# Gated attention on eight cores: the 519 steps of the program given to the engines in another order

**Trace summary.** The page is one execution under the profiler, slowest core; times in us unless marked ns, Lnnn a source line. Parts: engine busy times, 40 slices in busy tenths (PEclk is TensorE's granted clock), DMA queues, the critical chain, the costliest instruction groups (busy, mean ns, idle before and its releaser), DMA issues.

```text
span 147.6 us, 3002 instructions; the slowest of 8 cores (143.2 to 147.6 us)
## 1 busy us (share of the span) xinstructions
PE 129.6 (88%) x998; PEld 75.9 (51%) x998; DVE 104.1 (71%) x224; ACT 95.7 (65%) x252; POOL 91.1 (62%) x94
## 2 busy tenths in 40 slices
PE   6749998998767897699999999999999999959960
PEld 2322234856545684257853445676555666835550
DVE  2620989996999997973325799956699963785263
ACT  4010499985669776796785787579966599920620
POOL 6531499999999484950066989964999900452010
PEclk9999999999999999999999999999999999995998
DMA  4999899700003000000000060000010000000000
GB/s 90 140 215 275 205 284 316 190 12 0 0 2 71 5 0 0 4 0 0 4 0 0 4 140 7 0 0 0 4 36 0 0 4 2 0 22 0 0 0 20
DMA packets 4847, 7.58 MB, mean 51 GB/s; under 512 B 672, under 2 KB 2720, under 8 KB 4832
## 3 DMA queue, kind: packets, MB, share of 16 engines
q1 hardware_dynamic: 4832, 7.39, 20.7%
HBM read 5.82 MB, written 0.13 MB: 40 GB/s over the span
## 4 chain that ended last, share of the span: by engine, by line
PE 45%; POOL 18%; issue 14%; DVE 13%; DMA 6%; ACT 1%; SPq 1%; POOLq 1%; DVEq 0%
PE psV L991 7%; PE psS L976 6%; POOL rot L535 6%; DMA wqkv_sb<-in_wqkv 6%; PE psX L1193 4%; POOL rn L497 4%; PE psY L1095 3%; PE psX L1051 3%; PE psX L1056 2%; PE psX L1203 2%; POOL table L516 2%; PE psY L1081 2%; PE psY L1115 2%; PE psY L1101 1%; POOL k_rn L497 1%
## 5 line engine op out<-in xcount | busy, mean ns | idle before, releaser
L527 POOL TENSOR_TENSOR pool_sum<-pool_sum,p 128x512 f32<-128x512 f32 x16 | 21.6, 1350 | 12.3 <-ACT p L584 10.6
L535 POOL TENSOR_TENSOR rot<-raw,table 128x256 f32<-128x256 f32 x22 | 21.4, 995 | 4.6 <-ACT raw L599 4.1
L497 POOL TENSOR_TENSOR rn<-ss,neg_half 128x8 f32<-128x8 f32 x11 | 19.4, 1771 | 3.1 <-DVE ss L817 3.0
L584 ACT ACTIVATE p<-psS 128x512 f32<-128x512 f32 x32 | 18.2, 605 | 3.0 <-PE psS L976 2.7
L991 PE MATMUL psV<-p,a_values 128*64 128x256 f32 x128 | 19.2, 423 | 0.0
L976 PE MATMUL psS<-qT,kT 128*128 128x512 f16 x64 | 17.7, 381 | 0.0
L641 ACT ACTIVATE pr<-psY,less 128x128 f32<-128x128 f32 x40 | 14.2, 386 | 3.8 <-DVE less L837 3.8
L599 ACT ACTIVATE raw<-psX 128x512 f32<-128x512 f32 x11 | 6.6, 610 | 9.5 <-PE psX L1054 7.8
L527 POOL TENSOR_TENSOR pool_sum<-p 128x512 f32<-128x512 f32 x4 | 5.2, 1292 | 11.7 <-ACT p L584 10.4
L991 PEld LDWEIGHTS psV<-p,a_values 128*64 128x64 f32 x128 | 8.6, 148 | 6.2 <-issue 3.5
L1095 PE MATMUL psY<-kT,qz 128*64 128x128 f32 x80 | 10.9, 279 | 0.0
(11 more groups left out here) (182 smaller groups left out, 316.7 us busy)
## 6 DMA issues: line engine op xcount, KB each, us to landing
wqkv_sb<-in_wqkv SPq DMA_DIRECT2D x2, 768.0 KB, 11.1
v_mix<-v_own SPq DMA_DIRECT2D x11, 128.0 KB, 3.8
w_sb<-in_w SPq DMA_DIRECT2D x1, 682.0 KB, 9.4
qk_scale<-in_scales SPq DMA_DIRECT2D x2, 256.0 KB, 7.8
wo_sb<-in_wo SPq DMA_DIRECT2D x2, 256.0 KB, 9.6
rope<-in_rope SPq DMA_DIRECT2D x1, 384.0 KB, 10.1
w_sb<-in_w SPq DMA_DIRECT2D x1, 384.0 KB, 11.1
x_in<-in_x SPq DMA_DIRECT2D x2, 128.0 KB, 2.9
```

What stands on the lines that cost most here:

```text
L497: pool.tensor_tensor(dst, src, neg_half[:, 0:src.shape[1]], ALU.pow).then_inc(roots_done, 1)
L527: pool.tensor_tensor(pool_sum[:, :], before_it, p32[:, u % RING, :], ALU.add).then_inc(a_pool_added, 1)
L535: final = pool.tensor_tensor(dst[:, :, :, a:a + hd], src[:, :, :, c:c + hd], sines[:, :, :, a:a + hd], ALU.mult)
L584: act.activation(p32[:, u % RING, :], psS[:, u % 2, :], ACT.Exp, scale=ATT_SCALE).then_inc(a_exps, 1)
```

**Old kernel.**

| | before |
|---|---|
| time, median of 3 (lowest to highest) | 148.85 us (148.81 to 149.16) |
| span of the profiled execution, slowest core | 147.6 us (cores 143.2 to 147.6) |
| PE (TensorE) busy | 129.6 us, 88% |
| DVE (VectorE) busy | 104.1 us, 71% |
| ACT (ScalarE) busy | 95.7 us, 65% |
| POOL (GpSimd) busy | 91.1 us, 62% |
| the chain that ended last, by engine | PE 45%, POOL 18%, issue 14%, DVE 13%, DMA 6% |

**Reference program.**

```python
xn = layernorm(x)                                   # x: (2, 1024, 128), float32
# the global branch: 8 heads of queries, one head of keys and values, dim 64
a = layernorm(xn) * norm_g
q, k, v = heads(a @ Wq), (a @ Wkv)[..., :64], (a @ Wkv)[..., 64:]
sim = einsum('bhid,bjd->bhij', l2norm(q * 16) * 4, l2norm(k) * 4)
s = layernorm((softmax(sim) @ v) @ Wout) * out_norm_g
# the local branch: two layers, window 64, 8 heads
h = xn
for l in range(2):
    q, k, v = split(shift_token(h) @ wqkv[l])
    q, k = rotary_xpos(l2norm(q) * q_scale[l], l2norm(k) * k_scale[l])
    h = h + local_attention(q, k, v) @ wo[l]        # own block of 64 keys and the one before
    t = layernorm(shift_token(h)) * ln_g[l] + ln_b[l]
    a, g = split(t @ w1[l] + b1[l])
    h = h + (a * gelu(g)) @ w2[l] + b2[l]
out = x + s * silu(h)
```

**Patch.** The list `SCHEDULE` is given in another order. The same 519 steps are in it, none is new and none is gone, and each engine runs the same instructions on the same buffers. The queue that issues the transfers isn't built from the list. The diff, with the lines of the list that are spoken of; all 43 lines of it differ:

```diff
 SCHEDULE = [(step.split(".")[0], int(step.split(".")[1])) for step in """
-    xstats.0 xstats.1 xroot.0 xnorm.0 xroot.1 turnx.0 nroot.0 xnorm.1 early.0 lanes.0 fill.2 turnx.1 lanes.1
-    early.1 fill.1 project.0 table.0 project.1 raw.0 xstats.2 square.0 sine.0 projectv.0 raw.1 square.1
-    cosine.0 project.2 keep.0 sine.1 lengths.0 project.3 acopy.0 cosine.1 acopy.1 root.0 projectv.1 rotate.0
-    raw.2 raw.3 lengths.1 q.0 square.2 rotate.1 root.1 project.4 qsq.0 norm.0 square.3 lengths.2 T.0 keep.1
-    xroot.2 project.5 norm.1 copyqk.0 lengths.3 root.2 T.1 scores.0 xnorm.2 copyqk.1 root.3 qlen.0 square.4
-    aturn.2 square.5 scores.1 maximum.0 acopy.2 lengths.4 table.1 exp.0 kv.0 maximum.1 sine.2 cosine.2 exp.1
-    weights.0 sine.3 rotate.2 ksq.0 fill.3 probs.0 weights.1 raw.4 nroot.1 copyprobs.0 cosine.3 fill.4 probs.1
-    norm.2 values.0 copyprobs.1 rotate.3 qroot.0 raw.5 values.1 take.0 kvals.0 T.2 take.1 norm.3 output.0
-    root.4 copyqk.2 klen.0 T.3 qunit.0 scores.2 copyqk.3 table.2 sine.4 scores.3 maximum.2 residual.0 cosine.4
-    exp.2 sine.5 projectv.2 maximum.3 qT.0 exp.3 table.3 weights.2 kroot.0 rotate.4 probs.2 keep.2 weights.3
-    copyprobs.2 qTcopy.0 table.4 norm.4 fill.1 values.2 kunit.0 table.5 probs.3 take.2 q.1 copyprobs.3 T.4
-    qsq.1 values.3 lengths.5 copyqk.4 kT.0 qlen.1 root.5 take.3 scores.4 kTcopy.0 cosine.5 rotate.5 qroot.1
-    output.1 norm.5 maximum.4 ascores.0 ascores.1 residual.1 aexp.0 qunit.1 T.5 aexp.1 shift.0 copyqk.5 add.1
-    ascores.2 ascores.3 aexp.2 mstats.0 qT.1 scores.5 qTcopy.1 mroot.0 aexp.3 add.2 mnorm.0 ascores.4 exp.4
...
-    rowtake.0 gelu.5 rowoutput.0 join.1 scores.7 gate.5 add.17 rowresidual.0 aexp.18 T.8 maximum.7 add.18
-    ascores.19 copyqk.8 ascores.20 down.1 exp.7 scores.8 store.1 aexp.19 weights.7 turnx.3 avalues.15 early.3
-    add.19 aexp.20 ascores.21 lanes.3 collect.1 maximum.8 probs.7 aexp.21 sums.1 add.20 copyprobs.7 project.9
-    invert.1 exp.8 ascores.22 add.21 spread.1 ascores.23 square.9 divide.1 projectv.5 raw.9 weights.8 aexp.22
-    sine.9 alinear.0 cosine.9 aexp.23 keep.5 lengths.9 probs.8 project.10 rotate.9 copyprobs.8 root.9 ystats.0
-    ascores.24 square.10 values.7 raw.10 add.23 ascores.25 take.7 lengths.10 sine.10 values.8 norm.9
-    avalues.16 take.8 avalues.17 join.2 root.10 aexp.24 output.4 aexp.25 cosine.10 rotate.10 T.9 yroot.0
-    avalues.18 residual.4 copyqk.9 norm.10 add.25 ascores.26 shift.2 ynorm.0 aexp.26 T.10 mstats.2 scores.9
-    add.26 copyqk.10 scores.10 mroot.2 maximum.9 mnorm.2 exp.9 avalues.19 maximum.10 turnh.2 avalues.20
...
-    gate.8 values.10 invert.2 down.2 aexp.27 spread.2 take.9 store.2 add.27 ogain.0 take.10 ascores.29 otanh.0
-    divide.2 aexp.28 output.5 oput.0 aexp.29 add.28 ascores.30 residual.5 ascores.31 aexp.30 shift.3 add.29
-    aexp.31 avalues.24 mstats.3 avalues.25 add.31 avalues.26 mroot.3 avalues.27 join.3 avalues.28 mnorm.3
-    avalues.29 avalues.30 avalues.31 turnh.3 collect.3 copyh.3 sums.3 up.9 invert.3 up.10 gelu.9 spread.3
-    gelu.10 gate.9 divide.3 up.11 gate.10 alinear.1 gelu.11 gate.11 ystats.1 down.3 store.3 yroot.1 otanh.1
-    ynorm.1 ogain.1 oput.1
+    fill.2 fill.1 xstats.0 xstats.1 xroot.0 xroot.1 xnorm.0 turnx.0 lanes.0 early.0 project.0 nroot.0 xnorm.1
+    square.0 raw.0 acopy.0 project.1 turnx.1 raw.1 table.0 lengths.0 sine.0 sine.1 root.0 xstats.2 lanes.1
+    square.1 projectv.0 lengths.1 acopy.1 cosine.0 cosine.1 early.1 project.2 rotate.0 rotate.1 keep.0 q.0
+    project.3 square.2 qsq.0 root.1 norm.0 square.3 qlen.0 table.1 norm.1 raw.2 T.0 project.4 xroot.2 T.1
+    copyqk.0 cosine.2 lengths.2 lengths.3 scores.0 raw.3 xnorm.2 copyqk.1 sine.2 projectv.1 keep.1 qroot.0
+    maximum.0 aturn.2 acopy.2 exp.0 qunit.0 scores.1 maximum.1 sine.3 nroot.1 cosine.3 weights.0 root.2 fill.3
+    root.3 rotate.2 kv.0 raw.4 rotate.3 exp.1 weights.1 ksq.0 probs.0 klen.0 fill.4 kvals.0 qT.0 square.4
+    qTcopy.0 project.5 probs.1 table.2 copyprobs.0 q.1 copyprobs.1 raw.5 kroot.0 square.5 norm.2 norm.3
+    kunit.0 lengths.4 values.0 take.0 values.1 T.2 take.1 T.3 cosine.4 table.3 kT.0 copyqk.2 scores.2 copyqk.3
+    sine.4 scores.3 root.4 rotate.4 output.0 kTcopy.0 ascores.0 maximum.2 cosine.5 exp.2 maximum.3 residual.0
+    ascores.1 exp.3 projectv.2 weights.2 weights.3 sine.5 probs.2 aexp.0 ascores.2 qsq.1 copyprobs.2 probs.3
+    copyprobs.3 values.2 values.3 lengths.5 norm.4 rotate.5 take.2 T.4 root.5 norm.5 keep.2 fill.1 take.3
+    output.1 T.5 aexp.1 ascores.3 residual.1 copyqk.4 qlen.1 shift.0 mstats.0 aexp.2 aexp.3 add.1 ascores.4
+    ascores.5 aexp.4 aexp.5 scores.4 copyqk.5 ascores.6 ascores.7 aexp.6 aexp.7 mroot.0 mnorm.0 turnh.0
+    scores.5 copyh.0 qroot.1 up.0 qunit.1 maximum.4 up.1 gelu.0 gate.0 gelu.1 gate.1 qT.1 qTcopy.1 maximum.5
...
+    rowvalues.0 aexp.18 aexp.19 sums.1 lanes.3 rowtake.0 rotate.8 keep.4 rowoutput.0 rowresidual.0 ascores.20
+    norm.8 early.3 project.9 invert.1 table.5 copyqk.7 add.17 square.9 T.8 raw.9 cosine.9 project.10 scores.7
+    lengths.9 copyqk.8 maximum.7 square.10 scores.8 sine.9 raw.10 sine.10 aexp.20 spread.1 ascores.21
+    lengths.10 maximum.8 projectv.5 exp.7 divide.1 alinear.0 exp.8 keep.5 weights.7 root.9 weights.8 probs.7
+    ascores.22 root.10 probs.8 copyprobs.7 ystats.0 rotate.9 norm.9 copyprobs.8 values.7 aexp.21 values.8
+    cosine.10 rotate.10 take.7 take.8 norm.10 ascores.23 aexp.22 T.9 yroot.0 aexp.23 output.4 residual.4
+    ynorm.0 ascores.24 T.10 shift.2 mstats.2 mroot.2 copyqk.9 scores.9 copyqk.10 scores.10 mnorm.2 ascores.25
+    turnh.2 avalues.16 maximum.9 exp.9 maximum.10 copyh.2 avalues.17 aexp.24 avalues.18 exp.10 add.18
+    avalues.19 avalues.20 add.19 avalues.21 aexp.25 avalues.22 avalues.23 up.6 ascores.26 up.7 collect.2
...
+    add.27 sums.2 down.2 ascores.28 invert.2 ascores.29 store.2 take.10 aexp.28 ogain.0 output.5 spread.2
+    residual.5 ascores.30 aexp.29 divide.2 ascores.31 shift.3 add.28 avalues.24 otanh.0 avalues.25 add.29
+    aexp.30 aexp.31 avalues.26 mstats.3 oput.0 mroot.3 mnorm.3 avalues.27 avalues.28 avalues.29 avalues.30
+    avalues.31 collect.3 turnh.3 add.31 copyh.3 join.3 sums.3 up.9 gelu.9 up.10 gelu.10 invert.3 spread.3
+    gate.9 up.11 divide.3 gate.10 gelu.11 gate.11 alinear.1 ystats.1 down.3 store.3 yroot.1 ynorm.1 ogain.1
+    otanh.1 oput.1
 """.split()]
```

**After the run.** New time over old: 0.9674, so faster.

The new order takes 143.74 us (median of 4, 143.03 to 143.94) against 148.83 us before: a ratio of 0.9674, 95% interval 0.963 to 0.9717, so 5.1 us faster. Ratios leave out the runs in which the cores of a die show a lower TensorE clock than usual; the kernel with only the middle of the list exchanged had no others, so it has no ratio.

What follows compares the result with a forecast made beforehand. The prediction took TensorE to be nearly full from about 60 us, with GpSimd's queue holding up the stretch before. 148.85 - 2.5 + 1.0 gave about 147.3 us, with 8 chances in 10 of 144.3 to 151.0 us.

Steps and rivals of the forecast that it cites:

- Faster, by GpSimd's key root: Between 30 and 60 us: the keys' root comes at least 3.66 us sooner, filling 2.5 of TensorE's 5.57 us idle; chance 0.56.
- From about 60 us on TensorE does nearly nothing but work: After about 60 us: TensorE is nearly always working, so an order can win only in the stretch before that.
- The cost of 1 us for the later opening and units 2 and 3: root.2 and root.3 behind the second norm delay units 2, 3 and first MLP; project.2 waits for shifted rows: 1 us together.
- The tail has nearly the same order: End of the kernel: order nearly unchanged and no work removed; no gain or cost was entered for it.
- The sum: Whole kernel: 148.85 - 2.5 + 1.0, about 147.3 us.
- The way to a slower kernel: add.18 to add.21 behind mroot.2: 5.4 us of late GpSimd adds hold up the exponentials' ring; about 151 us; slower chance 0.32.

**Why the prediction was right in its direction and wrong in size and place.**

**The main cause.** The reordered kernel gains because VectorE takes the statistics and the norm of the first MLP group ahead of the second query unit (and GpSimd the root for them ahead of the query root, with its adds behind both), while TensorE has score products ready meanwhile. With the query unit put back ahead of the statistics, and the adds beside the norm, the kernel takes 148.13 us instead of 143.74, by the ratios of the two 4.3 of the 5.1 us. Before the change TensorE waits at two places there, 1.05 us for the parts of the query and 1.26 us for the normed rows; after it, at neither. In the kernel with the piece put back it waits there once, 3.04 us, and on six of eight cores a stretch with a granted clock of 0.83 to 0.85 follows, which is worth another 1.6 us. How much is due to the query unit and how much to the adds was not tried apart; and moving the same piece in the old order brought nothing (148.87 us, and 153.66 us in a second form), so that it is enough by itself is not shown.

**Faster, by GpSimd's key root: right direction, wrong cause.** The prediction let the earlier root of the keys bring the gain: it said that TensorE's 5.57 us of idle time between 30 and 60 us would be filled by 2.5 us. The root ends 8.5 us sooner, the first score product comes 5.2 us sooner, and 2.2 us of idle time go. But the next step that the rest depends on, the shift of the first MLP's rows, starts at 55.04 us where it was 54.59 on the slowest cores. With the key chain put back late in the new order the kernel still takes 144.60 us: the chain is worth about 1.2 us, and these come behind the shift, where TensorE has fewer score products left. Ahead of it the wait for the keys' parts, 3.04 us on the slowest core, is followed by a stretch at half clock (a granted clock of 0.83 from 40 to 50 us, where it was 1.00), on seven of eight cores. On the eighth, whose clock stayed at 1.00, the shift starts at 50.0 us; the core with the best clock before has it at 52.1 us. So a gain of the predicted kind was there, and the clock and the later start of some cores took it back.

**"From about 60 us on TensorE does nearly nothing but work": the step that failed.** The prediction put what the order does from there on at nothing. From the first shift (about 55 us) to the end of the span the old order took 93.0 us and the new one 86.9 us on the slowest cores, and from the first shift to the last 77.2 and 72.8 us on every core, with the same instructions. Of these 4.4 us, 3.9 are three waits that are gone, each of TensorE for VectorE: for the last residual, the normed rows and the query's parts. The list of waits of before (engine and line waited for: us in total, times, longest us) already had them; the first line below is of the stretch ahead of the shift:

```profile
PE psY L1101 <- DVE pr L844: 1.8, 2, 1.1
PE psX L1171 <- DVE x L850: 1.7, 2, 1.6
...
PE psX L1181 <- DVE h L884: 1.3, 1, 1.3
...
PE psV L961 <- DVE q L757: 1.1, 1, 1.1
```

They are short, 1.1 to 1.6 us each. The prediction passed over two of them; the third, for the query's parts, is nearly the whole of the 1.08 us that it counted as idle from 50 to 60 us, but it put that to GpSimd and the keys and not to VectorE.

**The cost of 1 us for the later opening and units 2 and 3: not shown by itself.** The first shift starts 0.45 us later on the slowest core and 2.1 us sooner on the one with the whole clock, with score products ahead of it and the clock in it. No run puts these pieces back alone.

**"The tail has nearly the same order": wrong.** The first output tile moved behind the last residual on VectorE. Before, its last two passes took 1.04 and 1.37 us and TensorE waited 1.56 us for the residual. With the tile put back ahead, the kernel takes 144.68 us, about 1.1 us more. On three of eight cores before, a stretch at half clock followed the wait and cost another 1.7 us.

**The sum.** 2.5 - 1.0 = 1.5 us were predicted, 5.1 measured; 143.74 us lies 0.6 us under the range. The term that was missing is the order on VectorE at the first MLP, 4.3 us. (The three pieces put back one at a time, the query unit, the key chain and the output tile, cost 4.3, 1.2 and 1.1 us, more than 5.1 together, so they don't add up.)

**The way to a slower kernel: it did not happen.** Four adds do stand behind the root of the second layer's statistics, and run in one row of 5.78 us:

```profile
111.77 0.56 POOL L497 TENSOR_TENSOR frs<-f_var,neg_half 128x1 f32<-128x1 f32 x1 [4.53 <-DVE f_var L877]
112.30 5.78 POOL L527 TENSOR_TENSOR pool_sum<-pool_sum,p 128x512 f32<-128x512 f32 x4
```

but TensorE has multiplications with the values to do that don't need them, and its list of waits between 110 and 120 us is empty.

**Why the norm itself is shorter.** Each half of it that reads the residual from SBUF took 1.26 and 1.23 us before, while GpSimd was adding, and 0.32 and 0.31 us after; the halves that read PSUM took 0.33 and 0.34 us in both. The Trainium skill, page "SBUF — State Buffer", section "Who interferes with whom", says that tensor_scalar is among the VectorE instructions that can enter a mode with two ports, that one in such a mode contends with GpSimd, and that whichever issues first has the shared pair of ports for its whole instruction while the other is blocked. Beside the adds this trace agrees (1.26 for 0.32 us); beside the query root it does not: all four passes of the norm, 57.55 to 58.59 us, lie within that root's 1.64 us from 57.49 us on and are not longer. The Trainium skill, page "PSUM — Partial Sum Buffer", section "Engine vs sequencer instructions", calls the queues of ScalarE, VectorE and GpSimd strict FIFO; this trace agrees: the statistics had their rows at 54.5 us and began at 57.24 us, behind the query's passes.

**What to carry to other kernels.**

Where a list sets the order on all engines, look at each short wait of the bounding engine in the list of waits, also where its busy share is near 100%, and ask what stands ahead of the awaited step on the engine that releases it: here a query unit that could wait, and the adds beside the norm, cost 4.3 us. It can pay to hold GpSimd's large elementwise work back beside an urgent VectorE step: the norm took 1.0 us so, and 2.9 us beside the adds. And judge an order by taking pieces out of the whole: two orders cut and joined got new waits at the seam, and one such joint took 152.19 us, 2.3% more than the slower of the two. Where cores differ in start and clock, compare them between two fixed steps, here from the first shift to the last: before and after, all eight cores then agree within 0.1 us.

**What the runs showed that was not expected.**

- VectorE's last output pass of 128x128 took 1.37 us before, beside GpSimd's adds, and 0.29 us after, without them; the one ahead of it, beside adds in both, took 1.04 and 0.91 us. A GpSimd root over 128x8 or less, 1.64 us long, did not lengthen VectorE's passes.
- A wait of TensorE of 3.04 us was followed by a stretch at 1.2 GHz both in the new order (0.83 from 40 to 50 us) and in the order with the query unit put back (0.71 from 65 to 70 us, but on six of eight cores only), and one of 1.56 us on three cores before (0.83 from 130 to 140 us) and not on the other five. In the new order a wait of 1.90 us for the keys' parts was followed by it on one core, and one of 1.91 us on another was not. Cores of one execution differ in part by this: 136.7 to 141.9 us after.
- ScalarE's change between exponentials and gelus costs 1.28 us. Two more changes, and what waited for them, went with 153.66 us.
